# Layer 3 of a four-layer kernel: column transform and mode products alternate by chunks of rows

**Trace summary.** How to read it: one execution, slowest core, us unless ns; L and a number is a source line. 1 busy time by engine, 2 the same in 40 slices (tenths; PEclk the granted TensorE clock), 3 DMA queues, 4 the chain that set the end, 5 groups by cost and what they waited for, 6 DMA issues and landing times.

```text
span 976.8 us, 20647 instructions; the slowest of 8 cores (966.3 to 976.8 us)
## 1 busy us (share of the span) xinstructions
PE 758.4 (78%) x8412; PEld 542.7 (56%) x8412; DVE 559.3 (57%) x1552; ACT 262.6 (27%) x637; POOL 368.9 (38%) x502
## 2 busy tenths in 40 slices
PE   0676999999972488799999984059999995678666
PEld 0652766698872464756688874023444443468554
DVE  3897488667695878488847786721212113333341
ACT  0221022235755231012224755102111110432000
POOL 6774188636455945078816546200000004010000
PEclk9889799999965688799989985579999998789787
DMA  7752011110000283011100000286673100409961
GB/s 208 151 90 65 1 50 47 49 46 2 2 0 1 65 123 73 22 34 50 31 1 3 2 1 1 58 219 127 127 118 80 50 1 2 87 1 176 174 110 28
DMA packets 84619, 60.46 MB, mean 62 GB/s; under 512 B 49128, under 2 KB 69772, under 8 KB 84396
## 3 DMA queue, kind: packets, MB, share of 16 engines
q1 hardware_dynamic: 84525, 59.14, 28.2%
HBM read 47.30 MB, written 8.86 MB: 58 GB/s over the span
## 4 chain that ended last, share of the span: by engine, by line
PE 62%; DVE 21%; ACT 5%; issue 4%; POOL 4%; DMA 3%; SPq 1%; DVEq 0%; POOLq 0%; ACTq 0%
PE bank L1194 8%; PE bank L1082 5%; PE bank L1212 5%; PE bank L1049 5%; PE bank L1271 3%; PE bank L1289 3%; PE bank L1027 3%; PE bank L1061 3%; PE bank L1151 3%; DVE columns L1385 3%; PE bank L1199 2%; PE bank L1258 2%; PE bank L1110 2%; DVE low_columns L390 2%; ACT columns L880 2%
## 5 line engine op out<-in xcount | busy, mean ns | idle before, releaser
L705 POOL TENSOR_TENSOR columns<-columns 128x128 f32<-128x128 f32 (+1 forms) x272 | 121.1, 447 | 76.9 <-DVE columns L1436 74.9
L1436 DVE TENSOR_TENSOR columns<-bank,columns 128x384 f32<-128x384 f32 (+1 forms) x272 | 126.5, 538 | 17.1 <-PE bank L1049 17.0
L1647 DVE SCALAR_TENSOR_TENSOR columns<-bank,columns 128x512 f32<-128x512 f32 x40 | 26.1, 689 | 129.1 <-ACT columns L894 129.1
L607 POOL TENSOR_TENSOR columns<-columns 128x132 f32<-128x132 f32 (+4 forms) x70 | 56.7, 809 | 96.7 <-DVE columns L1486 86.4
L1194 PE MATMUL bank<-x_rows,up_mats 120*128 120x512 f32 x160 | 76.1, 618 | 20.3 <-DMA x_rows<-scratch_x 20.3
L762 POOL MEMSET columns<- 128x12544 f32 x1 | 10.6, 10551 | 190.8 <-DVE low_columns L1652 190.8
L334 PE MATMUL bank<-low_columns 128*128 128x8 f32 (+2 forms) x72 | 15.1, 330 | 70.3 <-DVE low_columns L390 57.5
L1049 PE MATMUL bank<-columns,low_columns 96*128 96x384 bf16 (+1 forms) x272 | 63.9, 332 | 6.3 <-DVE columns L1436 2.0
L717 POOL TENSOR_TENSOR low_columns<-low_columns 128x8 f32<-128x8 f32 (+1 forms) x32 | 64.0, 2003 | 9.2 <-DVE low_columns L363 7.3
L1194 PEld LDWEIGHTS bank<-x_rows,up_mats 120*128 120x128 f32 x160 | 29.3, 193 | 61.6 <-issue 61.6
L1082 PE MATMUL bank<-columns 128*32 128x128 f32 (+1 forms) x1632 | 59.1, 279 | 0.5 <-POOL columns L705 0.5
(11 more groups left out here) (212 smaller groups left out, 1548.5 us busy)
## 6 DMA issues: line engine op xcount, KB each, us to landing
x_rows<-scratch_x SPq DMA_DIRECT2D x24, 418.8 KB
columns<-in_w3r SPq DMA_DIRECT2D x12, 520.0 KB, 10.9
columns<-in_w3i SPq DMA_DIRECT2D x12, 520.0 KB, 12.5
columns<-scratch_xb SPq DMA_DIRECT2D x32, 192.0 KB
scratch_xn<-columns SPq DMA_DIRECT2D x8, 512.0 KB, 3.8
columns<-scratch_xn SPq DMA_DIRECT2D x8, 512.0 KB, 11.7
low_columns<-in_w3r SPq DMA_DIRECT2D x4, 520.0 KB, 12.5
low_columns<-in_w3i SPq DMA_DIRECT2D x4, 520.0 KB, 14.2
```

Of the source, the lines that this page charges most:

```text
L607: link(nc.gpsimd.tensor_tensor(o, a, b_, op), gp, "pool")
L705: nc.gpsimd.tensor_tensor(form(1), form(0), form(1), add).then_inc(S["comb_ready"], 1)
L1436: v.tensor_tensor(sb[:, o:o + n], bank[(0, 1, 2, 7)[c % 4]][:, 0:n], sb[:, x:x + n], mult).then_inc(S["bx_ready"], 1)
```

**Old kernel.**

| what | us |
|---|---|
| median of three runs (lowest, highest) | 976.83 (976.51, 977.42) |
| the profiled execution's own time | 978.54 |
| span of its slowest core, core 4 | 976.8 |
| spans of the eight cores | 966.3 to 976.8 |
| busy, share of the span: PE, DVE, ACT, POOL | 78%, 57%, 27%, 38% |
| layer 2, from its first matmul (L1194) to its last | 644.8 to about 819 |
| PE busy in the stretch 680 to 800, of 120 us | 120 |
| PE waits at L1297 for the moved sums (DMA) | 6.6 |
| layer 3 from the last residual of layer 2 to the end | 819.7 to 976.8 |

**Task.**

```python
def _gn(v, G=32, eps=1e-5):          # group norm over (rows, channels of a group)
    ...
    return ((g - m) / jnp.sqrt(s + eps)).reshape(v.shape)

def _L3_conv_ref(x, weight_real, weight_imag):      # x: 32 channels of 128x128; weights (32, 32, 128, 65)
    weight = jax.lax.complex(weight_real, weight_imag)
    multiplier = symmetric_padding(weight, (H, W), (H, W))
    x_ft = symmetric_padding(rfftshift(jnp.fft.rfft2(x, norm='forward')), (H, W), (H, W))
    out_ft = jnp.einsum('bixy,ioxy->boxy', x_ft, multiplier)
    return jnp.fft.irfft2(irfftshift(out_ft), s=(H, W), norm='forward')

# --- layer 2 ---  up-filter, leaky relu, down-filter
x = x + _L2_conv_ref(_gn(x), L2_conv_bias, L2_conv_up_filter, L2_conv_dn_filter)
# --- layer 3 ---
x = x + _L3_conv_ref(_gn(x), L3_conv_weight_real, L3_conv_weight_imag)
```

**Change tried.** The group norm writes in four parts of eight images with a signal for each, and the row transform starts with the first. Five of its 16 evictions (pairs 7, 9, 11, 13, 15) go to DVE. The negation is made by chunks, and the column transform and the products alternate: the transforms of chunks 0 and 1, then for each chunk its products and the transform of the chunk two later, into two mode buffers. The products use four banks (0, 1, 6, 7) in place of eight. The smaller mode buffers leave room for six weight buffers: four chunks are requested in layer 2, one after the norm, one after the row transform, two as products free theirs. In the inverse transform, the half of the first sum that needs only chunks 0 to 3 is made before the wait for chunks 4 to 7, and the small D64 products come ahead of the loop over q.

```diff
--- before.py
+++ after.py
@@ -264,9 +264,11 @@
         NW = NO * KR * 65
         XM = XP
         NXM = 65 * 4 * KR
-        X3 = XM + NS * NXM - NPIX
-        G3 = XM + NS * NXM
-        YK = G3 + 64 * 192
+        NXB = 2
+        X3 = XM + NXB * NXM
+        G3 = X3 + NW
+        WB2 = G3 + 64 * 192
+        YK = WB2 + 2 * NW
         YK64 = YK + 8 * 128
         CK = YK + 2048
         WB0 = CK + NCONST3
@@ -277,8 +279,10 @@
         Z64 = Z3 + 4 * 256
         OO = XM
         assert ZERO + 390 <= CK and TT + 2 * 512 <= SB and Z64 + 128 <= YK
-        WB = ((WB0, WB0 + NW, XR + NO * W, G3, G3 + NW) * 2)[:NS]
-        assert XR + NO * W + NW <= ST
+        WB = ((WB0, WB0 + NW, WB2, WB2 + NW, XR + NO * W, X3) * 2)[:NS]
+        assert XR + NO * W + NW <= ST and NPIX <= NW and ZERO + 390 <= WB2
+        Y3_BANK = (0, 1, 6, 7)
+        G3_DVE = (7, 9, 11, 13, 15)
 
         def cst(col, n, lo=0, hi=128):
             return sb[lo:hi, CST + col:CST + col + n]
@@ -299,7 +303,7 @@
             taps_loaded lines_made lines_stored mats_loaded bias_loaded edges_made xp2_raw xp2_stored pads_ready
             blocks_loaded0 blocks_loaded1 up_psum up_copied y_ready dn_psum dn_last_psum dn_copied dn_last_copied
             out2_psum x2_done
-            k_loaded yk_moved z64_psum z64_ready g3_psum g3_ready g3_neg xm_zeroed xm_psum xm_ready xm_second_ready w_loaded0 w_loaded1 w_loaded2 w_loaded3
+            k_loaded yk_moved yk_first_moved z64_psum z64_ready g3_psum g3_ready g3_second_ready g3_neg xm_zeroed xm_psum xm_ready xm_second_ready w_loaded0 w_loaded1 w_loaded2 w_loaded3
             w_loaded4 w_loaded5 w_loaded6 w_loaded7
             y3_psum y3_masked y3_own z3_psum z3_ready o_psum o_ready o_stored""".split()
         S = {n: ctx.enter_context(nc.semaphore(n)) for n in names}
@@ -412,8 +416,11 @@
                     nc.vector.tensor_tensor(at(g, img), at(g, img), at(RS, grp), mult).then_inc(S["xn_ready"], 1)
                 dve.wait_ge(S["xn_ready"], 4 * (k + 1))
                 return
-            link(nc.vector.tensor_tensor(at(X3, img), at(XR, img), at(MN, grp), sub), dve, "dve")
-            nc.vector.tensor_tensor(at(X3, img), at(X3, img), at(RS, grp), mult).then_inc(S["gn_ready"], 1)
+            img, grp = [[128, 8], [4, 32], [1, 4]], [[0, 8], [1, 32], [0, 4]]
+            for q in range(4):
+                x, g = XR + 1024 * q, X3 + 1024 * q
+                link(nc.vector.tensor_tensor(at(g, img), at(x, img), at(MN, grp), sub), dve, "dve")
+                nc.vector.tensor_tensor(at(g, img), at(g, img), at(RS, grp), mult).then_inc(S["gn_ready"], 1)
 
         def image_stats(dve, src, n0, n1, st=ST):
             for j, n in enumerate(range(n0, n1)):
@@ -474,7 +481,7 @@
 
         def modes_at(u, j, half):
 
-            return at(XM + NXM * (u // 2) + 2 * KR * half + 8 * (u % 2) + 4 * j, [[4 * KR, 65], [2, 2], [1, 2]], 64 * half, 64 * half + 64)
+            return at(XM + NXM * (u // 2 % NXB) + 2 * KR * half + 8 * (u % 2) + 4 * j, [[4 * KR, 65], [2, 2], [1, 2]], 64 * half, 64 * half + 64)
 
         @block.sync
         def _(sp):
@@ -576,26 +583,25 @@
 
             for u in range(2, NU):
                 load_blocks(u)
-                if u in (3, 5):
-                    load_weights((u - 3) // 2)
-            sp.wait_ge(S["gn_ready"], 1)
-            load_weights(2)
-            for c in (3, 4):
-
-                sp.wait_ge(S["xm_psum"], -(-NW * (c - 2) // (4 * 192)))
-                load_weights(c)
+                if u >= 4:
+                    load_weights(u - 4)
+            sp.wait_ge(S["gn_ready"], 4)
+            load_weights(4)
+            sp.wait_ge(S["g3_psum"], 16)
+            load_weights(5)
             for c in range(NS):
-                if c + 5 < NS:
+                if c + 6 < NS:
 
                     sp.wait_ge(S["y3_psum"], 3 * (c + 1))
-                    load_weights(c + 5)
+                    load_weights(c + 6)
 
                 sp.wait_ge(S["y3_own"], 3 * (c + 1))
                 lo, half = 32 * (c % 4), c // 4
+                moved = S["yk_moved"] if half else S["yk_first_moved"]
                 for r in range(4):
                     sp.dma_start(at(YK + 512 * half + 32 * r, [[128, 4], [1, 32]], lo, lo + 32),
-                                 at(YM + KG * NO * c, [[32, 4], [1, 32]], 32 * r, 32 * r + 32)).then_inc(S["yk_moved"], 16)
-                sp.dma_start(at(YK64 + NO * half, [[1, NO]], lo, lo + 32), at(YM64 + NO * c, [[1, NO]], 0, 32)).then_inc(S["yk_moved"], 16)
+                                 at(YM + KG * NO * c, [[32, 4], [1, 32]], 32 * r, 32 * r + 32)).then_inc(moved, 16)
+                sp.dma_start(at(YK64 + NO * half, [[1, NO]], lo, lo + 32), at(YM64 + NO * c, [[1, NO]], 0, 32)).then_inc(moved, 16)
             for q in range(4):
                 sp.wait_ge(S["o_ready"], q + 1)
                 sp.dma_start(io["out"][2 * q:2 * q + 2].rearrange("n h w -> h n w"), at(OO + 256 * q, [[128, 2], [1, 128]])).then_inc(S["o_stored"], 16)
@@ -760,8 +766,6 @@
 
             gp.wait_ge(S["x2_done"], NU)
             nc.gpsimd.memset(sb[:, XM:X3], 0.0).then_inc(S["xm_zeroed"], 1)
-            gp.wait_ge(S["g3_psum"], 16)
-            nc.gpsimd.memset(sb[:, X3:G3], 0.0).then_inc(S["xm_zeroed"], 1)
 
         @block.scalar
         def _(act):
@@ -913,22 +917,26 @@
 
 
             for u in range(16):
+                if u in G3_DVE:
+                    continue
                 act.wait_ge(S["g3_psum"], u + 1)
                 for c in range(2):
                     last = nc.scalar.activation(at(G3 + 2 * u + 32 * c, [[1, 2], [96, 2], [192, 64]]), pat(u % 2, 128 * c, [[256, 2], [64, 2], [1, 64]]), ACT.Copy)
                 last.then_inc(S["g3_ready"], 1)
+            act.wait_ge(S["xm_zeroed"], 1)
             for u in range(16):
 
                 act.wait_ge(S["xm_psum"], u + 1)
-                act.wait_ge(S["xm_zeroed"], 1 if NXM * (u // 2 + 1) <= X3 - XM else 2)
+                if u // 2 >= NXB:
+                    act.wait_ge(S["y3_psum"], 3 * (u // 2 - NXB + 1))
                 for j in range(2):
                     last = nc.scalar.activation(modes_at(u, j, 0), pat((2, 3, 4, 5)[2 * (u % 2) + j], 0, [[1, 65], [130, 2], [65, 2]], 0, 64), ACT.Copy)
                 last.then_inc(S["xm_ready"], 1)
             act.wait_ge(S["z64_psum"], 1)
-            nc.scalar.activation(sb[0:NO, Z64:Z64 + 128], bank[4][0:NO, 0:128], ACT.Copy).then_inc(S["z64_ready"], 1)
+            nc.scalar.activation(sb[0:NO, Z64:Z64 + 128], bank[0][0:NO, 256:384], ACT.Copy).then_inc(S["z64_ready"], 1)
             for q in range(4):
                 act.wait_ge(S["z3_psum"], q + 1)
-                nc.scalar.activation(sb[:, Z3 + 256 * q:Z3 + 256 * q + 256], bank[q][:, 0:256], ACT.Copy).then_inc(S["z3_ready"], 1)
+                nc.scalar.activation(sb[:, Z3 + 256 * q:Z3 + 256 * q + 256], bank[2 + q][:, 0:256], ACT.Copy).then_inc(S["z3_ready"], 1)
 
         @block.tensor
         def _(pe):
@@ -1249,65 +1257,81 @@
             ck = lambda col, n, hi=128: sb[0:hi, CK + col:CK + col + n]
             whole_round(pe, "pe", 32)
             pe.wait_ge(S["k_loaded"], 16)
-            pe.wait_ge(S["gn_ready"], 1)
+            in_g3 = lambda u: [w for w in range(u + 1) if w in G3_DVE]
             for u in range(16):
-                if u >= 2:
-                    pe.wait_ge(S["g3_ready"], u - 1)
+                pe.wait_ge(S["gn_ready"], u // 4 + 1)
+                if u - 2 in G3_DVE:
+                    pe.wait_ge(S["g3_second_ready"], len(in_g3(u - 2)))
+                elif u >= 2:
+                    pe.wait_ge(S["g3_ready"], u - 1 - len(in_g3(u - 2)))
                 for j in range(2):
                     n = 2 * u + j
                     last = mm(bank[u % 2][:, 256 * j:256 * j + 256], sb[:, X3 + 128 * n:X3 + 128 * n + 128], ck(K_FA, 256), start=True, stop=True)
                 last.then_inc(S["g3_psum"], 1)
-            pe.wait_ge(S["g3_neg"], 1)
-            for u in range(16):
-                if u >= 2:
-                    pe.wait_ge(S["xm_ready"], u - 1)
-                    pe.wait_ge(S["xm_second_ready"], u - 1)
-                for j in range(4):
-
-                    dst = bank[(2, 3, 4, 5)[2 * (u % 2) + j // 2]]
-                    for s in range(2):
-                        for a in range(2):
-                            o = G3 + 192 * (4 * u + j) + 96 * a
-                            last = mm(dst[64 * a:64 * a + 64, 130 * (j % 2):130 * (j % 2) + 130], sb[:, o + 32 * s:o + 32 * s + 64],
-                                      ck(K_FB + (65, 0)[s], 130), start=s == 0, stop=s == 1, skip_group_check=True)
-                last.then_inc(S["xm_psum"], 1)
-
-
-
-            pe.wait_ge(S["xm_ready"], 16)
-            pe.wait_ge(S["xm_second_ready"], 16)
+            def modes_out(c):
+
+                pe.wait_ge(S["g3_neg"], c + 1)
+                for u in (2 * c, 2 * c + 1):
+                    if u >= 2:
```

(103 more changed lines are left out.)

**Estimate beforehand.** The prediction took layer 3 to be bound by a chain of stages, from group norm to products waiting for weights. Gains of 14 (head), 23.5 (middle) and 3 us (end) sum to 40, less 2: 938 us, range 930 to 951.

**After the run.** The edit saved 2.4% of the run time.

The change makes the kernel faster, by less than was forecast. The median went from 977.47 us (six runs, 976.51 to 978.85) to 955.48 us; the ratio is 0.9755, 95% interval 0.9734 to 0.9775, so about 24 us. The forecast was 938 us, range 930 to 951.

A forecast was written before the change was run, and what follows sets the result against it.

The forecast's parts named there:

- the middle of the layer: Layer 3, column transform and products to the inverse transform: 73.6 us where it was 97.1 us, 23.5 us gained.
- waits for weights: Layer 3's products: 20.4 us of standing put down to weights, all to go as chunks arrive long before their products.
- the row transform: Layer 3: ScalarE's evictions, up to 1.25 us a pair, set the pace; sharing with DVE, end near 849 instead of 859.6.
- the head: Start of layer 3, norm to column transform: column transform starts near 850 instead of 864.3, 14 us gained.
- Layer 2 carried the two further chunks: Layer 2: blocks and weights need about 17 us against some 21 us of TensorE per group, so no stall.
- DVE's masks and evictions: Layer 3's middle: about 6 us per chunk against 8 on TensorE, hidden; otherwise end at 986 us (slower: chance 0.03).
- The end: End of layer 3, inverse transform: half of 5.92 us moves into the wait, 3 us gained.
- The allowance: Whole kernel: 2 us taken off the summed gain of 40 us for clocks and hand-overs.

**Why the prediction was wrong in size.**

The direction was right: faster was forecast, and the kernel went from 977.5 to 955.5 us. But 938 us with a range of 930 to 951 was forecast, so the gain was about 24 us in place of 39. In the middle of the layer, from the first column transform to the moved sums, the kernel also became faster for another reason than the one forecast.

**The main cause of the outcome.** The kernel became faster because layer 3 starts its column transform 10.2 us earlier after its group norm, because two fewer chunks of weights (2.08 MB each) are on their way while TensorE works through short matmuls, and because part of the inverse transform moved into a wait (3.2 us). It did not become faster still because four chunks are on their way there, and their transfers hold up TensorE's instruction fetches. With these four chunks never loaded, and their products reading other weights, the changed kernel took 940.2 us; with the same transfers made but read and waited for by no product, it took 954.5 us, as the changed kernel itself does (954.2). And the kernel before, in its old order, fell to 954.5 us when only its weight traffic was taken out of layer 3. With no weights on their way in layer 3 of either kernel the new order is worth 14.3 us (954.5 to 940.2); the rest of the gain, 9 us by the medians and 12 us by the profiles of the middle, is stops and slow matmuls that the smaller traffic no longer causes. How much of this rest comes from the two chunks fewer, and how much from where the other four now fall, no run shows.

**The step that failed: what the stops are.** The prediction read 20.4 us of stops before the products of the kernel before as waits for weights, and let them all go because every chunk would now arrive long before its products. The chunks did arrive in time, and 9.06 us of stops remained. Their places showed it already in the trace of before: 127 and 128 matmul records apart (an f32 matmul leaves two) where a chunk of products has 130, so they drift through the chunks, while a wait for weights stands ahead of a chunk's first product. The profile calls them "issue", time in which the engine waited for nothing that it shows. 128 matmuls and 128 weight loads are 256 instructions, the 16.4 KB of one packet of the instruction queue, and each of the 22 stops on the eight cores of the changed kernel ends 1.3 to 1.9 us after such a packet has landed. Transfers that nobody reads cause the same stops, and without transfers none is left on any core, though as many packets are fetched: so transfers delay the instructions.

**The size of that step.** The middle, from the first column transform to the moved sums, was to take 72.6 us and took 83.0. Without the late transfers it took 69.4, so the sum was 3 us too high for a middle without traffic, and the traffic cost 13.6 us that the sum did not hold: 9.06 us of stops, and about 4 us of slower records in the disturbed chunks. The longest stop left a granted clock of 0.66 in its stretch of 10 us, and the 47 records after it took 5.25 us where 64 take 3.70 us at a clock of 1.00.

**The step that was mis-sized: the row transform.** The prediction took ScalarE's evictions (two of 0.62 us a pair of images) as the pace of the row transform and let DVE's help shorten it to about 17 us, so that the head, from the norm's first subtraction to the first column transform, would gain 14 us. It gained 10.2 us: 6.4 from starting on the first quarter of the norm (2.6 us after the norm's start in place of 9.0) and 4.2 from a negation of 0.4 us in place of 4.6. The row that the prediction read has ScalarE busy for 16.7 us with 32 evictions, so 1.04 us a pair and not 1.25: the two overlap. The row transform took 21.1 us where it took 20.7, because TensorE needs 1.12 us a pair, 2.24 of the 2.32 us in which two pairs pass through the two banks. With all evictions back on ScalarE the kernel took 955.9 us.

**The steps that held.** Layer 2 carried the two further chunks without a stop: TensorE was busy for 20.00 of 20 us in a stretch where transfers filled 91% of the DMA engines, and from the layer's first matmul to its last it took 174.1 to 174.8 us on the eight cores of either kernel. DVE's masks and evictions stayed hidden: in the run without late weights TensorE was busy for 10.00 of 10 us and DVE for 6.86. The end gained 3.2 us of a forecast 3, in part by luck: the sums that moved into the wait saved 2.2 us (5.92 to 3.71) and not 3, and the two last stages of the inverse transform, for which nothing was forecast, 1.0 (from 6.7 to 5.7).

**The allowance.** The prediction took off 2 us for clocks and hand-overs, so its range had no room for a stop that it believed gone; 951 is 4.5 us short of the median.

**What stays open.** The fetch at the stop of 3.98 us is itself 1.38 us long in the trace; on the eight cores of the kernel without late weights such packets took 0.88 to 1.44 us. So it is not slower but late. Without late weights a packet starts, on the slowest core, within 0.6 us of the record at which a block begins when blocks are counted on from the first stop in steps of 127 to 128 records, so a whole block ahead of its use; the one at this stop starts, by the same count, 6.0 us after TensorE passed that record, an estimate from the places of the stops. The Trainium skill, "DMA: Bandwidth & Descriptors", section "Queues, rings and completion order", has each DMA engine take turns between its queues, a packet at a time, by which a fetch would not wait for a whole transfer; no run here shows how the engines took their turns. The traces show that the fetch starts too late, not what holds it back, and no run puts the transfers on another queue or cuts them smaller.

**What to carry to other kernels.**

When TensorE stops with no releaser in the profile ("issue"), count matmul records between the stops before naming a cause: a fixed distance that drifts through the program's own loop points at the code and not at the data. Where short matmuls run, here 128 records in 4 us, large transfers are best made in another stage even if their data are not late; here layer 2, with 128 records in about 16 us, carried two chunks more in the same 174.1 to 174.8 us. Before moving evictions to a second engine, compare the matmul time of a step with its length: 2.24 of 2.32 us left 0.08 us a step to gain.

**What the runs showed of the hardware that was not expected.**

- Weight transfers at about 200 GB/s, with the DMA engines full, stopped TensorE for up to 5.0 us on the slowest core of the kernel before, after each 127 or 128 f32 matmul records, and did so too where no product reads them (up to 4.3 us on the slowest core); without them 12 instruction packets passed in 65 us and TensorE never stopped.
- Every one of these stops, 22 on the eight cores of the changed kernel and 47 on those of the kernel before, ends 1.2 to 2.1 us after the end of a 16,384-byte packet of the instruction queue. That packet takes no longer than others (1.38 us at one stop, 0.88 to 1.44 us without late weights); it starts later.
- The cost is not the stops alone: 14.3 us between transfers made for nobody and no transfers, of which 10.0 us were stops on the slowest core of the former.
- Alternating the two stages with two buffers in place of eight, with no weight traffic in layer 3 of either kernel, changed the middle from 70.5 to 69.4 us: nothing was lost by halving the products' banks and quartering the mode buffers.
